# An order of work for each engine and batch of a non-local block, and two scalings moved to ScalarE

**Profiler page.** One profiled execution on the slowest core, in us unless ns is written; L12 is line 12 of the kernel. 1 busy time (PEld: TensorE's weight loads), 2 busy tenths in 40 slices (PEclk: granted clock), 3 DMA queues, 4 the chain that ended last, 5 costly groups with the idle time before them and its releaser, 6 DMA issues.

```text
span 332.6 us, 3217 instructions; the slowest of 8 cores (324.8 to 332.6 us)
## 1 busy us (share of the span) xinstructions
PE 282.4 (85%) x960; PEld 183.6 (55%) x960; DVE 283.6 (85%) x548; ACT 190.6 (57%) x289; POOL 98.0 (29%) x99
## 2 busy tenths in 40 slices
PE   0695977979899899998999889988998976959964
PEld 0364856737675567555766566556755653525521
DVE  1325665998999999999999999999999999989733
ACT  0243686746386748665775667574867464542224
POOL 0008176255333550436052535253333000000000
PEclk9978987989999999999999999999999996997979
DMA  6596000000002620063005500361022001302204
GB/s 151 167 274 244 0 3 1 0 0 2 1 0 85 212 100 0 28 237 131 2 0 187 209 0 0 108 230 59 0 89 109 3 0 50 148 0 99 100 0 197
DMA packets 10353, 26.82 MB, mean 81 GB/s; under 512 B 1504, under 2 KB 2144, under 8 KB 10336
## 3 DMA queue, kind: packets, MB, share of 16 engines
q1 hardware_dynamic: 9216, 26.22, 22.6%
q10 hardware_dynamic: 1120, 0.40, 0.5%
HBM read 13.51 MB, written 13.11 MB: 80 GB/s over the span
## 4 chain that ended last, share of the span: by engine, by line
PE 44%; DVE 35%; issue 11%; ACT 4%; DMA 2%; POOL 2%; SPq 0%; DVEq 0%; ACTq 0%
PE banks L353 12%; DVE probs L781 11%; PE banks L446 9%; PE banks L478 9%; PE banks L418 4%; PE banks L420 4%; PE banks L419 4%; DVE y_sb L802 4%; DVE x_ring L832 3%; DVE half_max L682 3%; PE banks L367 3%; DVE pair_probs L679 3%; DVE quad_probs L705 3%; DVE pair_probs L770 3%; DMA x_ring<-in_x 2%
## 5 line engine op out<-in xcount | busy, mean ns | idle before, releaser
L446 PE MATMUL banks<-probs,gT_scaled 100*128 100x400 f32 (+1 forms) x256 | 93.8, 510 | 8.2 <-DVE probs L781 6.1
L592 ACT ACTIVATE probs<-banks,neg_max 125x800 f32<-125x800 f32 x64 | 58.8, 923 | 45.5 <-DVE neg_max L689 45.5
L781 DVE SCALAR_TENSOR_TENSOR probs<-pair_probs,ratio,probs 100x800 f32<-100x800 f32 x64 | 78.8, 1273 | 0.0
L446 PEld LDWEIGHTS banks<-probs,gT_scaled 100*128 100x128 f32 (+1 forms) x256 | 48.2, 192 | 47.2 <-DVE probs L781 7.8
L418 PE MATMUL banks<-theta_hi,phi_hi 128*125 128x400 f32 x128 | 53.1, 415 | 11.8 <-ACT probs L592 7.5
L478 PE MATMUL banks<-y_sb,Ww_scaled 128*128 128x400 f32 x128 | 51.0, 556 | 10.6 <-DVE Ww_scaled L823 6.8
L306 POOL TENSOR_TENSOR theta_lo<-theta,theta_hi 128x800 fp32r<-128x800 f32 x14 | 32.0, 2286 | 89.1 <-ACT theta_hi L583 89.1
L353 PE MATMUL banks<-x_ring,tw_sb 128*128 128x400 f32 x128 | 48.8, 527 | 8.8 <-DMA x_ring<-in_x 8.8
L622 ACT ACTIVATE x_ring<-x_ring,bn_c,bn_a 128x800 f32<-128x800 f32 x32 | 33.0, 1051 | 37.7 <-DVE x_ring L832 37.3
L420 PE MATMUL banks<-theta_hi,phi_lo 128*125 128x400 f32 x128 | 45.9, 359 | 0.0
L419 PE MATMUL banks<-theta_lo,phi_hi 128*125 128x400 f32 x128 | 45.9, 359 | 0.0
(11 more groups left out here) (60 smaller groups left out, 271.9 us busy)
## 6 DMA issues: line engine op xcount, KB each, us to landing
x_ring<-in_x SPq DMA_DIRECT2D x32, 400.0 KB, 4.9
out<-x_ring SPq DMA_DIRECT2D x32, 400.0 KB, 2.5
tw_sb<-in_theta_wT ACTq DMA_DIRECT2D x1, 128.0 KB, 6.1
gw_sb<-in_g_wT ACTq DMA_DIRECT2D x1, 128.0 KB, 7.8
Ww_sb<-in_W_wT ACTq DMA_DIRECT2D x1, 128.0 KB, 8.7
tb_sb<-in_theta_b ACTq DMA_DIRECT2D x1, 0.5 KB, 8.8
gb_sb<-in_g_b ACTq DMA_DIRECT2D x1, 0.5 KB, 10.1
bn<-in_bn_params ACTq DMA_DIRECT2D x1, 5.0 KB, 8.3
```

The lines of the kernel that those rows point to most:

```text
L446: mm = nc.tensor.matmul(banks[:, Y_AT[c], 0:CW], gT_scaled[0:rows(t), b % 2, t * P:(t + 1) * P], probs[0:rows(t), b % 2, t, chunk(c)], sta ...
L592: nc.scalar.activation(pairs_of(probs[0:WL, b % 2, t, half(h)]), score_ps(t, h)[0:WL], ACT.Exp, bias=neg_max[0:WL, b % 2, t:t + 1], accum_ ...
L781: nc.vector.scalar_tensor_tensor(out=probs[0:WK, b % 2, t, half(h)], in0=pair_probs[0:WK, b % 2, t // 2, half(h)], scalar=ratio[0:WK, b % ...
```

**Starting point.**

| | before |
|---|---|
| time, median of 3 runs (lowest to highest) | 336.13 us (335.43 to 336.4) |
| time of the profiled execution | 334.86 us |
| its span, slowest core (core 1) | 332.6 us |
| spans of the eight cores | 324.8 to 332.6 us |
| mean granted TensorE clock, core 1 | 0.951 |
| TensorE matmul busy | 282.4 us (85%) |
| VectorE busy | 283.6 us (85%) |
| ScalarE busy | 190.6 us (57%) |
| GpSimd busy | 98.0 us (29%) |
| chain that ended last | TensorE 44%, VectorE 35%, issue 11%, ScalarE 4% |

**Computes.**

```python
B, C, T, V = x.shape                                   # 64, 256, 64, 25; C2 = 128
g_x = psp(conv1x1(x, g_w, g_b))                        # means over 1, 4, 8, 16 windows of t: (B, C2, 29*25)
phi = g_x
g_perm = jnp.swapaxes(g_x, 1, 2)
theta = conv1x1(x, theta_w, theta_b).reshape(B, C2, T * V)
theta = jnp.swapaxes(theta, 1, 2)                      # (B, 1600, C2)
f = jnp.einsum('bnc,bcs->bns', theta, phi)
f = jax.nn.softmax(f, axis=-2)                         # over the 1600 positions
y = jnp.einsum('bns,bsc->bnc', f, g_perm)
y = jax.nn.softmax(y, axis=-2)                         # over the 1600 positions again
y = jnp.swapaxes(y, 1, 2).reshape(B, C2, T, V)
z = conv1x1(y, W_w, W_b) + x
inv = jax.lax.rsqrt(bn_var + eps)
z = (z - bn_mean[None, :, None, None]) * (inv * bn_gamma)[None, :, None, None] + bn_beta[None, :, None, None]
return jax.nn.relu(z)
```

**Patch.**

- Each engine's loop of phases is replaced by a written-out list for all eight batches. The order of the steps differs between engines and from batch to batch, and so does the order of the four parts of each y chunk.
- The PSUM banks of scores, theta, g, the transpose, y and output are given by batch, and TensorE's waits for reuse follow from the new order.
- The scaling of gT (four tiles a batch) and of W (once a batch) moves from VectorE to ScalarE. The scaled W has two buffers in place of one.
- In the opening, TensorE makes both halves of theta of batch 0 and then g in two halves, each after its half of the window sums. ScalarE runs one exponential on a constant first. Nothing is put in front of TensorE's first theta matmul: it stands idle until x has landed.
- At the end, TensorE finishes y of batches 6 and 7 before the output matmuls of both.
- A helper leaves out waits that an earlier wait of the same engine already covers.

```diff
-        Ww_scaled = sb("Ww_scaled", [P, C])
+        Ww_scaled = sb("Ww_scaled", [P, 2, C])
...
-        SCORE_AT = ((4, 6), (2, 4), (0, 6), (4, 0))
-        THETA_AT = (2, 6)
-        G_AT, GT_AT = 2, 0
-        Y_AT = (7, 6, 1, 0)
-        OUT_AT = (4, 2, 2, 0)
+        SCORE_AT = (
+            ((2, 6), (6, 2), (4, 0), (4, 0)),
...
+        GT_AT = (1, 3, 7, 0, 0, 6, 2, 4)
...
+        def waiting(engine):
+            reached = {}
+
+            def after(signal, count):
+
+                if count > reached.get(signal.name, 0):
+                    reached[signal.name] = count
+                    engine.wait_ge(signal, count)
+            return after
...
+            def make_first_g(pair):
+                after(g_w_landed, 16)
+                after(first_quads_ready[pair], CH)
+                cols = slice(pair * FINE // 2, (pair + 1) * FINE // 2)
+                for h in range(CH):
+                    mm = nc.tensor.matmul(banks[:, G_AT[0], cols], gw_sb[:, h, :], quad_sums[:, h, cols],
+                                          start=(h == 0), stop=(h == CH - 1))
+                if pair == 1:
+                    mm.then_inc(g_ready, 1)
...
+            make_theta(0, 0)
+            make_theta(0, 1)
+            make_first_g(0)
+            make_first_g(1)
+            make_theta(1, 1)
+            pe.wait_ge(phi_fine_ready, 1)
+            scores(0, 0, 1)
...
+            make_y(7, 3, 3)
+            make_y(7, 2, 3)
+            pe.wait_ge(y_saved[0], 8)
+            pe.wait_ge(y_saved[2], 7)
+            make_out(6, 3)
...
+            def scale_gT(b, t):
+                after(gT_saved, b + 1)
+                after(zinv_ready, b + 1)
+                cols = slice(t * P, (t + 1) * P)
+                nc.scalar.activation(gT_scaled[0:rows(t), b % 2, cols], gT[0:rows(t), b % 2, cols], ACT.Copy,
+                                     scale=zinv[0:rows(t), b % 2, t:t + 1]).then_inc(gT_scaled_ready[t], 1)
...
+            def scale_W(b):
+                after(weights_landed, 16 * 2)
+                after(yzinv_ready, b + 1)
+                nc.scalar.activation(Ww_scaled[:, b % 2, :], Ww_sb[:], ACT.Copy, scale=yzinv[:, b % 2:b % 2 + 1]
+                                     ).then_inc(W_ready, 1)
...
+            load_table()
+            save_theta(0, 0)
```

More of the change, by code:

```diff
@@ L240, in phase, with store @@
[L240 to L248, removed]
+                    sp.dma_start(x_half(b, h)[:, half(pair)], x_dram[b, :, h, half(pair)]
+                                 ).then_inc(x_landed[b % XBATCHES][h], 16)
+            def store(b, k):
+                h, pair = k // 2, k % 2
+                sp.wait_ge(relu_done[k], b + 1)
+                sp.dma_start(out_dram[b, h, :, half(pair)], x_half(b, h)[:, half(pair)]).then_inc(stored[h], 16)
@@ new lines, in _ @@
+            for pair in range(2):
+                for h in range(CH):
+                    sp.dma_start(x_half(0, h)[:, half(pair)], x_dram[0, :, h, half(pair)]
+                                 ).then_inc(first_landed[h][pair], 16)
+            for h in range(CH):
+                sp.wait_ge(first_landed[h][1], 16)
+            load_x(1, 1)
+            load_x(1, 0)
+            load_x(2, 0)
+            load_x(3, 0)
+            load_x(2, 1)
+            load_x(3, 1)
+            store(0, 3)
@@ new lines, in _ @@
+            store(0, 2)
+            load_x(4, 1)
+            store(0, 0)
+            store(0, 1)
+            load_x(4, 0)
+            store(1, 2)
+            store(1, 3)
+            load_x(5, 1)
+            store(1, 0)
+            store(1, 1)
+            load_x(5, 0)
+            store(2, 0)
+            store(2, 1)
+            load_x(6, 0)
+            store(2, 3)
+            store(2, 2)
+            load_x(6, 1)
+            store(3, 3)
+            store(3, 2)
+            load_x(7, 1)
@@ L249, in _ @@
+            store(3, 0)
+            store(3, 1)
+            load_x(7, 0)
+            store(4, 0)
+            store(4, 1)
+            store(4, 3)
+            store(4, 2)
+            store(5, 3)
+            store(5, 2)
+            store(5, 0)
+            store(5, 1)
+            store(6, 3)
+            store(6, 2)
+            store(6, 1)
+            store(6, 0)
+            store(7, 3)
+            store(7, 2)
+            store(7, 1)
+            store(7, 0)
             for h in range(CH):
@@ new lines, in _ @@
+            pair_half(1, 1)
+            pair_half(1, 0)
+            level_1_phi(0)
+            quads(1)
+            pair_half(2, 0)
+            save_theta_lo(1, 1)
+            save_level_1_lo(0)
+            bn_power()
+            pair_half(2, 1)
+            quads(2)
+            level_1_phi(1)
+            pair_half(3, 0)
+            save_phi_lo(1)
+            save_theta_lo(1, 0)
+            pair_half(3, 1)
+            save_level_1_lo(1)
+            quads(3)
+            save_phi_lo(2)
@@ L335, in _, with keep_clock @@
+            quads(7)
+            save_theta_lo(7, 1)
+            level_1_phi(7)
+            save_phi_lo(7)
+            save_theta_lo(7, 0)
+            save_level_1_lo(7)
         @block.tensor
         def _(pe):
-            def after(signal, b):
-                if b >= 0:
-                    pe.wait_ge(signal, b + 1)
+            after = waiting(pe)
+            def keep_clock(n):
+                pe.wait_ge(ident_made, 1)
+                for i in range(n):
+                    nc.tensor.matmul(banks[:, WARM_AT, 0:P], ident[:], ident[:], start=True, stop=True)
@@ new lines, in make_y, with add_x @@
+                after(gT_scaled_ready[t], b + 1)
+                after(merged[t][c // 2], b + 1)
+                nc.tensor.matmul(banks[:, Y_AT[b][c], 0:CW], gT_scaled[0:rows(t), b % 2, t * P:(t + 1) * P],
+                                 probs[0:rows(t), b % 2, t, chunk(c)],
+                                 start=(t == Y_ORDER[b][c][0]), stop=(t == Y_ORDER[b][c][-1])
+                                 ).then_inc(y_part_made[c][t], 1)
+            def add_x(b, k):
+                h, pair = k // 2, k % 2
+                for c in range(2):
+                    nc.tensor.matmul(unit(OUT_AT[b][k])[:, c, :], ident[:], x_half(b, h)[:, chunk(2 * pair + c)],
+                                     start=True, stop=False)
@@ L524, in _ @@
-            opening()
-            for p in range(B + 2):
-                phase(p)
+            make_theta(0, 0)
[5 more added lines that the diff above has]
+            scores(0, 0, 1)
+            pe.wait_ge(theta_saved[0], 1)
+            scores(0, 0, 0)
+            pe.wait_ge(theta_saved[1], 1)
+            scores(0, 2, 0)
+            pe.wait_ge(theta_saved[1], 2)
+            scores(0, 2, 1)
@@ new lines, in _ @@
+            pe.wait_ge(probs_ready[1][1], 1)
+            transpose_phi(1)
+            pe.wait_ge(probs_ready[3][0], 1)
+            make_g(2)
+            pe.wait_ge(theta_saved[0], 2)
+            scores(1, 2, 1)
+            pe.wait_ge(phi_fine_ready, 3)
+            scores(1, 0, 1)
+            pe.wait_ge(probs_ready[3][1], 1)
+            scores(1, 1, 1)
+            pe.wait_ge(gT_saved, 2)
+            scores(1, 0, 0)
+            pe.wait_ge(probs_ready[0][0], 2)
+            scores(1, 2, 0)
@@ new lines, in _ @@
+            pe.wait_ge(theta_saved[1], 3)
+            make_y(0, 3, 1)
+            make_y(0, 2, 1)
+            make_y(0, 2, 3)
+            make_y(0, 3, 2)
+            pe.wait_ge(probs_ready[3][0], 2)
+            scores(2, 0, 1)
+            pe.wait_ge(probs_ready[3][1], 2)
+            scores(2, 2, 1)
+            make_y(0, 2, 2)
+            make_y(0, 3, 3)
+            make_y(0, 2, 0)
+            make_y(0, 3, 0)
+            pe.wait_ge(theta_saved[0], 3)
+            make_y(0, 1, 2)
+            make_y(0, 1, 3)
@@ new lines, in _ @@
+            make_y(0, 1, 0)
+            make_y(0, 1, 1)
+            pe.wait_ge(y_saved[3], 1)
+            make_y(0, 0, 3)
+            make_y(0, 0, 0)
+            make_y(0, 0, 1)
+            make_y(0, 0, 2)
+            pe.wait_ge(y_saved[1], 1)
+            scores(2, 0, 0)
+            pe.wait_ge(y_saved[2], 1)
+            transpose_phi(3)
+            pe.wait_ge(gT_saved, 4)
+            pe.wait_ge(y_saved[0], 1)
+            scores(2, 2, 0)
+            pe.wait_ge(probs_ready[0][0], 3)
@@ new lines, in _ @@
+            make_out(0, 0)
+            pe.wait_ge(theta_saved[1], 4)
+            make_theta(3, 0)
+            pe.wait_ge(res_added[0], 1)
+            make_y(1, 2, 3)
+            make_y(1, 2, 0)
+            make_y(1, 2, 1)
+            pe.wait_ge(theta_saved[0], 4)
+            scores(3, 2, 1)
+            pe.wait_ge(probs_ready[3][1], 3)
+            make_out(0, 1)
+            make_y(1, 1, 1)
+            pe.wait_ge(probs_ready[3][0], 3)
+            scores(3, 0, 1)
+            make_y(1, 1, 3)
@@ new lines, in _ @@
+            make_y(1, 1, 2)
+            make_y(1, 2, 2)
+            make_y(1, 1, 0)
+            pe.wait_ge(res_added[1], 1)
+            scores(3, 0, 0)
```

(243 more changed lines are left out.)

1397 lines of the change are left out of this document (928 added, 469 removed), and 15 rows, old and new, of tables (SCORE_AT, Y_ORDER).

**After the run.** The kernel now needs 9.1% less time.

The changed kernel takes 305.65 us (median of 4 runs, 303.32 to 306.67) where the kernel before takes 335.78 us on the same chip: a ratio of 0.909, with a 95% interval of 0.904 to 0.915.

A forecast was written before the change was run, and what follows sets the result against it. VectorE was taken to bound the kernel from about 80 to 290 us, TensorE 6% behind. Relief 6, end 5 and opening 5 us sum to 16 us off 336.1, so 320 us, range 309 to 329 us.

The forecast's parts named there:

- the end, counted as 5 us: Last outputs: y(7) made before output(6) hides both softmaxes behind matmuls; 5 us counted, since y(7) can wait for VectorE's merges.
- the two stops of TensorE, 6.8 us: At the end, TensorE stands still from 295.44 to 298.95 and 317.05 to 320.35 us while the softmax of y is finished.
- The relief, counted as 6 us in the full stretch: About 80 to 290 us: VectorE loses the scalings of gT and W, about 8 us there; 6 counted because of bank waits.
- The opening, counted as 5 us: From 45 to 80 us: earlier theta and g of the next batches, early table load; 5 of VectorE's 7.5 us idle gained.
- The strongest way to the other side: Each batch: fixed order misfits, late ScalarE work holds TensorE and VectorE 2 us or more; about 340 us; slower: 0.08.

**Why the prediction was too cautious.**

**The main cause.** The order of work brought most of the gain. On the slowest cores the span became shorter at its two ends: of 29.5 us, 10.5 lie before the first scores of batch 2 and 18.1 behind those of batch 7. With both scalings put back on VectorE, right after the sums are inverted, the new order took 318.9 us where the kernel before took 337.4, 18.5 us less at the same busy time of VectorE. Taking the scalings off VectorE in that order brought the other 13.2 us, down to 305.8. In the kernel's old order the move of the scalings alone brought nothing (ratio 1.000). That run was on a chip with less clock in the middle, but a core of it with a clock of 0.99 there took 179.4 us for the middle, where the kernel before takes 175.0: VectorE stood 9.0 us for the output matmuls instead of 1.1. The relief of VectorE pays only in an order that can use it.

**The direction was right.** It was said that VectorE bounds the middle with TensorE close behind, and that the change must gain from both. Both engines lost idle time: 19.5 us on TensorE and 13.6 us on VectorE.

**The step that failed most: the end, counted as 5 us.** The prediction took the two stops of TensorE, 6.8 us, and subtracted something for y of batch 7 waiting for its merges. From the first scores of batch 7 on, the slowest core became 18.1 us shorter (15.4 by the medians of the cores). With the output of batch 6 put back before y of batch 7 in the new order, the kernel took 19.1 us more (13 to 25 by the interval), part of it since VectorE's new list finishes y of batch 6 late. Three things were missing in the term. The first is the clock: the same matmuls cost 7.1 us less there, at 0.99 in place of 0.91, and this price was not in the sum, although the prediction had called the last output slow. The last two outputs took 10.78 us at a clock of 1.00 without a stop before them. Before, they took 14.7 us (7.33 + 7.35) at 0.77, each behind a stop of TensorE. The Trainium skill, TensorE: Matmul & The Clock Gate, "What's actually happening", has the clock halved after the array has been idle; the traces agree with it here. The second is that VectorE's list fits TensorE's: in the old order the same swap of the output of batch 6 and y of batch 7 gave nothing, as TensorE then stood 7.0 us for the merges of batch 7. The third is other idle time in that stretch: 18.7 us before, of which the two stops are only 6.8.

**The relief, counted as 6 us in the full stretch, was mis-sized too.** It is worth 13.2 us in the new order: by the traces of the two kernels on one chip, 9.0 us in the middle, 5.0 before it and 1.3 behind it. The prediction took 8.1 + 2.8 us of work from the old trace, and then only the part in the middle. But a small instruction costs what it waits for: on VectorE in the new order the scalings took 18.7 us, with a median of 280 ns and single ones of up to 1977 ns beside GpSimd. And the middle as a whole did not become 6 us shorter: it went from 175.0 to 174.1 us on the slowest cores, and by 3.8 us by the medians of the cores. The new order has a price there. With the scalings still on VectorE, its middle is 180.6 us. It does more of VectorE's other work in the middle (320 instructions, none a scaling, against 330 of which 25 were scalings), so that less is left for the end. A per-batch rate says little about a pipeline whose backlog changes.

**The opening, counted as 5 us, was too low but sound in kind.** Scores of batch 2 begin 10.5 us sooner (66.6 and 77.1 us). Three small edits in the opening of the old kernel (GpSimd's power for the batch norm behind the folding of phi, a bank of its own for the first g, ScalarE's table loaded early) gave 6.1 us, though the order of the middle was unchanged. The new order's first scores start later than before (24.9 and 22.0 us), as was said; the scores of batch 2 come sooner all the same, and TensorE makes a part of theta of batch 1 first.

**Less waiting of VectorE for GpSimd was not in the sum at all.** The 64 merges went from 78.8 to 71.3 us and the eight sums of four numbers from 5.1 to 1.2 us, 11.4 us of VectorE's time, with no edit to them. Part of what is called the gain of the order may be this. It was measured in the traces; what it is worth in the kernel's time was not tried alone, as no experiment moved GpSimd's list by itself.

**The strongest way to the other side**, ScalarE holding up the others for 2 us a batch, didn't come. ScalarE is busy for 202.3 of 303.1 us, and TensorE waits for its exponentials for about 6 us in all.

**What stays open.** The scalings bring nothing in the old order and 13.2 us in the new one, and the swap at the end brings nothing in the old and about 19 us in the new, so the parts are not independent, and no single split of the 30 us is right. Why the middle of the old order became longer with the scalings on ScalarE (by 4.4 us at a clock of 0.99), beyond VectorE's wait for the output, was not tried. The place of the scalings on VectorE matters, and only two places were tried, so another one might cost less than 13.2 us.

**What to carry to other kernels.**

When two engines are nearly full in the middle, look for the time at both ends: idle time there and the low clock after it are paid in full. Changing the order of one engine at one place tends to rename a wait; ask which engine's list then sets it, and move both. Read a small instruction's cost from its median and its maximum, since its mean may be waiting for another engine, which changes with the order.

**What the runs showed of the hardware.**

- A merge of 100x800 with two inputs in SBUF takes 1.04 us with GpSimd quiet, and 2.67 us when it started 0.3 us into GpSimd's subtraction of 2.15 us. A scaling of 100x128 on VectorE, of 280 ns, reached 1977 ns. A sum of 125x4 had a mean of 640 ns, with 562 to 1292 ns for the five of eight that fell beside GpSimd's sums, and a mean of 153 ns once none took longer than 161 ns.
- The same scaling of gT takes 392 ns on ScalarE and 275 ns on VectorE before, yet it is cheaper on ScalarE here, where its 32 instructions took 384 to 407 ns, with GpSimd busy or not.
- Chips differ in the clock that they grant in the middle: in the old order 1.00 on the slowest core of the chip of the first result, and 0.91 (with the new opening) and 0.93 (with the scalings on ScalarE) on another, where the kernel before took 341.3 and not 335.8 us. Cores of one chip differ too: in the last of these runs core 0 had 0.99 and core 6 had 0.93.
- TensorE's clock after a stop: the 16 matmul instructions behind each stop of 3.5 and 3.3 us had a mean clock of 0.77 and took 7.3 us; 32 of them without a stop had 1.00 and took 10.78 us.
